# Graph attention on one core: the adjacency's scaling two steps later, a tile's sums inverted in a step of their own

## The chip, the cores and the metric

The kernel runs on one core of a Trainium2 chip. Its time is the device time of one launch in microseconds, the median over several runs. A core has five engines that run on their own and wait for each other by semaphores: TensorE (PE, matrix products into PSUM banks), ScalarE (ACT, activations), VectorE (DVE, elementwise work, reductions, transposes of 32x32 squares), GpSimd (POOL, here one power per tile) and SyncE (SP, which issues all DMAs here). Each engine works through its instructions strictly in the order in which the program issues them, so an instruction that waits holds up all that stand behind it on its engine.

## What is computed

The inputs are `x` (3327 nodes, 512 features), a 0/1 adjacency `adj` (3327 x 3327) and the weights of three linear layers:

```python
q = x @ W_q.T + b_q; k = x @ W_k.T + b_k; v = x @ W_v.T + b_v
z = (q @ k.T) / sqrt(512) * adj
z = where(z == 0, -10000, z)
out = relu(softmax(z, axis=1) @ v)
y = layernorm(x + out)          # over the features, eps 1e-5
```

## The kernel before

Rows go in 26 tiles of 128 (the last one padded), columns in 7 blocks of 512 (the last one has 255). A preparation of some 120 us makes the transposed `x` and `V` as pairs of f16 numbers, high and low half, and the product `A` of the query and key weights. The main loop then goes over pairs of tiles, `p`, and for each over 14 steps `j`, one for each block of the even and of the odd tile. `tile_of(p, j, lag)` gives the tile and block whose first scores came `lag` steps ago; a negative lag looks ahead. Below, step 0 of a tile is the step of its first scores. The steps are an order within each engine, not a common clock: an engine runs ahead or behind as far as its semaphores allow.

What each engine does for a tile, by steps from its first scores (`BLOCKS` is 7):

- TensorE, steps 0 to 6: `scores` of a block, 12 matmuls of G (the tile's rows times A) with the transposed x into one of four banks. It may run ahead of VectorE by `RUN_AHEAD` blocks. Steps 14 to 20 (`LAG_V`): `times_v` of a block, 12 matmuls of the probabilities with V. So every step holds the scores of one tile and the product with V of the tile two before it. `scores` of block 0 waits for `g_low`. In step 11 of a pair `g_columns` makes G of the next pair.
- VectorE, steps 0 to 6: `fill_scores` (L537: bank plus a row constant, times the scaled adjacency `adj_t`; L541: where zero, the fill value) and `minimum` (L548); after block 6 the tile's lowest value becomes `exp_bias` (L552, L554). Steps 8 to 11 (`LAG_T`): `low_halves` (L560) and `turn_squares` (L568) of blocks 0 and 1, 2 and 3, 4 and 5, then 6. Steps 11 and 14: `keep_squares` (L581, four copies). Step 21 (`LAG_N`): `finish_tile`, which sums the exponentials' sums (L587), scales (L589) and inverts them (L591), multiplies the tile's product with V by the inverse (L597), adds the residual (L601) and takes the mean (L604). Step 23: `normalise` (L609). `take_g` writes G's low half (L523), of the odd tile in step 4 of its pair, of the next even tile in step 12; within a step it comes behind the squares' copies.
- ScalarE, steps 7 to 10 (`LAG_E`): `exponentials` (L407) of blocks 0 and 1, 2 and 3, 4 and 5, then 6, and behind each set its `high_halves` (through the copy in L334). The first waits for the bias and for `sums_taken` of the tile two before, since two tiles share a buffer `sums`. Behind them in each step `scale_adj` multiplies one block of the adjacency by a constant in place (also L334), block 0 of each tile after the wait for its load. `take_g` writes G's whole and its high half (L391, L334), first in step 4, last in step 12 of a pair. `square` (L419, L422) comes in step 22.
- SP: the adjacency of a tile is loaded into `adj_t` when the scores of the tile two before are all taken (`load_adj`, one DMA of 1.7 MB). `move_squares` issues 12 DMAs for each of two groups of blocks (0 to 3, 4 to 6) and moves squares of the turned probabilities to `pT`. Store and residual load stand between the two groups.

Seen in VectorE's and ScalarE's round of seven steps, the exponentials of tile t start in the step in which tile t+1 has its first scores, and there `finish_tile` ends tile t-2. `finish_tile` stands last in VectorE's step. A high half of a block waits until the block two before it has been transposed, as there are two buffers `pairs`.

Of the kernel before, what the change touches and what calls it, by code (L numbers as in the profile page):

```python
# [27 lines left out]
P = 128  # L28


def graph_attention_kernel(nc, x, adj, w_q, b_q, w_k, b_k, w_v, b_v, out):
    f32, f16, u32 = mybir.dt.float32, mybir.dt.float16, mybir.dt.uint32
# [9 lines left out]
    BLOCKS = -(-N // BLK)  # L42
# [7 lines left out]
    LAG_E, LAG_T = BLOCKS, BLOCKS + 1  # L50
# [5 lines left out]
    MOVED = 16 * QUADS * (QUADS - 1)  # L56
    KEEP_STEPS = [LAG_T + 3, 2 * BLOCKS]
    LAG_N = LAG_V + BLOCKS


    G_STEP, G_EVEN_STEP, G_ODD_STEP = BLOCKS + 4, BLOCKS + 5, 4
# [12 lines left out]
    with ctx:  # L74
        def sbuf(name, shape, dt):
            return ctx.enter_context(nc.sbuf_tensor(name, shape, dt))

        def sem(name):
            return ctx.enter_context(nc.semaphore(name))
# [14 lines left out]
        y = [sbuf(f"y{i}", [P, D], f32) for i in range(2)]  # L94
# [11 lines left out]
        mins = sbuf("mins", [P, BLOCKS], f32)  # L106
        lowest = sbuf("lowest", [P, 1], f32)
        total = sbuf("total", [P, 1], f32)
        inverse = sbuf("inverse", [P, 1], f32)
        row_sum = sbuf("row_sum", [P, 1], f32)  # L110
        minus_mean = sbuf("minus_mean", [P, 1], f32)
        square_sum = sbuf("square_sum", [P, 1], f32)
# [17 lines left out]
        score_bank, t_bank, o_bank, g_bank = bank[0:4], bank[2:4], bank[4:6], bank[6:8]  # L130
# [31 lines left out]
        sums_taken, total_ready, inverse_ready, out_taken, resid_added = (sem(n) for n in (  # L162
            "sums_taken", "total_ready", "inverse_ready", "out_taken", "resid_added"))
# [12 lines left out]
        def tile_of(p, j, lag):  # L176

            back = j - lag
            q, rest = divmod(back, STEPS)
            odd, b = divmod(rest, BLOCKS)  # L180
            if isinstance(p, int) and p + q < 0:
                return None, odd, b
            return 2 * (p + q) + odd, odd, b
# [12 lines left out]
        def softmax_blocks(p, j, lag):  # L196

            t, odd, i = tile_of(p, j, lag)
            return t, odd, SOFTMAX[i] if exists(t) and i < len(SOFTMAX) else ()
# [7 lines left out]
        def landed(t, odd):  # L207

            return 8 * (t - odd) + 16 * len(pieces(t))
# [3 lines left out]
        def exists(t):  # L213

            return t is not None and (not isinstance(t, int) or t < TILES)
# [3 lines left out]
        def _(sp):  # L219
# [53 lines left out]
            def move_squares(t, odd, g):  # L273

                sp.wait_ge(group_turned[g], t + 1)
                sp.wait_ge(pT_free[g], t + 1)
                for i in range(QUADS):
                    for j in range(QUADS):
                        if i != j:
                            sp.dma_start(*squares(odd, g, i, j)).then_inc(squares_moved[g], 16)  # L280

            def sp_step(p, j):
# [4 lines left out]
                for g, (_, end) in enumerate(GROUPS):  # L287
                    if end - 1 in blocks:
                        move_squares(t, odd, g)
                t, odd, b = tile_of(p, j, LAG_N)  # L290
                if exists(t) and b == 3:
# [40 lines left out]
        def _(act):  # L332
# [13 lines left out]
            def take_v(c, odd):  # L346
                act.wait_ge(v_product, c + 1)
                copy(V[:, bass.ds(c, 1), 0, :].rearrange("p a n -> p (a n)"), o_bank[odd][:, :], V_SCALE / WV_SCALE
                     ).then_inc(v_high, 1)
# [32 lines left out]
            def take_g(p, odd):  # L382

                t = 2 * p + odd
                act.wait_ge(g_product, p + 1)
                wait(act, g_low, t)
                if odd:
                    wait(act, scores_ready, STEPS * p)
                for k in range(KD):
                    col = (k % 2) * 2 * P + odd * P  # L390
                    nc.scalar.activation(g_full[:, k, :], g_bank[k // 2][:, col:col + P], ACT.Identity,  # L391
                                         bias=g_bias[:, k:k + 1], scale=G_SCALE / A_SCALE).then_inc(g_full_ready, 1)
                act.wait_ge(g_full_ready, KD * (t + 1))
                copy(G[odd][:, :, 0, :], g_full[:, :, :]).then_inc(g_high, 1)

            def scale_adj(t, odd, b):
                if b == 0:
                    act.wait_ge(adj_loaded[odd], landed(t, odd))
                cols = slice(b * BLK, b * BLK + width[b])
                copy(adj_t[odd][:, cols], adj_t[odd][:, cols], KAPPA).then_inc(adj_scaled, 1)  # L400
# [27 lines left out]
            take_g(0, 0)  # L428
            take_g(0, 1)
            take_v(TILES - 1, 1)  # L430
            for b in range(BLOCKS):
                scale_adj(0, 0, b)

            def act_step(p, j):
                if j == G_ODD_STEP and not (isinstance(p, int) and (p == 0 or p >= PAIRS)):
                    take_g(p, 1)
                t, odd, blocks = softmax_blocks(p, j, LAG_E)
                for b in blocks:
                    exponentials(t, odd, b)
                for b in blocks:  # L440
                    high_halves(t, odd, b)
                t, odd, b = tile_of(p, j, -BLOCKS)
                if exists(t):
                    scale_adj(t, odd, b)
                t, odd, b = tile_of(p, j, LAG_N)
                if exists(t) and b == 1:
                    square(t, odd)
                if j == G_EVEN_STEP and not (isinstance(p, int) and p + 1 >= PAIRS):
                    take_g(p + 1, 0)
# [13 lines left out]
        def _(dve):  # L463
# [57 lines left out]
            def take_g(t, odd):  # L521
                dve.wait_ge(g_high, t + 1)
                nc.vector.tensor_tensor(G[odd][:, :, 1, :], g_full[:, :, :], G[odd][:, :, 0, :], ALU.subtract  # L523
                                        ).then_inc(g_low, 1)
# [56 lines left out]
                    last = nc.vector.tensor_copy(dst, src)  # L581
                last.then_inc(squares_kept[g], 1)

            def finish_tile(t, odd):

                dve.wait_ge(probs_ready, BLOCKS * (t + 1))
                nc.vector.tensor_reduce(total[:, :], sums[odd][:, :], axis=AX.X, op=ALU.add).then_inc(sums_taken, 1)  # L587
                dve.wait_ge(sums_taken, t + 1)
                nc.vector.tensor_scalar(total[:, :], total[:, :], V_SCALE, None, ALU.mult).then_inc(total_ready, 1)  # L589
                dve.wait_ge(total_ready, t + 1)  # L590
                nc.vector.reciprocal(inverse[:, :], total[:, :]).then_inc(inverse_ready, 1)  # L591
                dve.wait_ge(inverse_ready, t + 1)
                dve.wait_ge(pT_free[-1], t + 2)
                wait(dve, stored[odd], 8 * (t - odd))
                if isinstance(t, int) and t == 0:
                    dve.wait_ge(bv_loaded, 16)
                nc.vector.scalar_tensor_tensor(out=y[odd][:, :], in0=o_bank[odd][:, :], scalar=inverse[:, :],  # L597
                                               in1=bv_rows[:, :], op0=ALU.mult, op1=ALU.add).then_inc(out_taken, 1)
                dve.wait_ge(out_taken, t + 1)
                dve.wait_ge(x_loaded[odd], ALL_X[odd] + landed(t, odd))  # L600
                nc.vector.scalar_tensor_tensor(out=y[odd][:, :], in0=y[odd][:, :], scalar=0.0, in1=x_in[odd][:, :],  # L601
                                               op0=ALU.max, op1=ALU.add, accum_out=row_sum[:, :]).then_inc(resid_added, 1)
                dve.wait_ge(resid_added, t + 1)
                nc.vector.tensor_scalar(minus_mean[:, :], row_sum[:, :], -1.0 / D, None, ALU.mult  # L604
                                        ).then_inc(mean_ready, 1)
# [14 lines left out]
            def dve_step(p, j):  # L620
                now, odd, b = tile_of(p, j, 0)
                if exists(now):
                    fill_scores(now, odd, b)
                before, odd_before, blocks = softmax_blocks(p, j, LAG_T)
                for b_before in blocks:
                    low_halves(before, odd_before, b_before)
                for b_before in blocks:
                    turn_squares(before, odd_before, b_before)
                if exists(now):
                    minimum(now, odd, b)  # L630
                for g, lag in enumerate(KEEP_STEPS):
                    t, odd_t, b_t = tile_of(p, j, lag)
                    if exists(t) and b_t == 0:
                        keep_squares(t, odd_t, g)
                if j == G_ODD_STEP and not (isinstance(p, int) and (p == 0 or p >= PAIRS)):
                    take_g(2 * p + 1, 1)
                if j == G_EVEN_STEP and not (isinstance(p, int) and p + 1 >= PAIRS):
                    take_g(2 * p + 2, 0)
                t, odd, b = tile_of(p, j, LAG_N)
                if exists(t) and b == 0:  # L640
                    finish_tile(t, odd)
                if exists(t) and b == 2:
                    normalise(t, odd)
# [181 lines left out]
```

## Time and profile before

| what | value |
|---|---|
| median of three runs | 1096.46 us (1096.18 to 1096.82) |
| the profiled execution, its own time | 1094.31 us |
| its span, first to last instruction | 1092.5 us |
| TensorE, busy share of the span | 97% |
| VectorE | 80% |
| ScalarE | 40% |
| mean granted TensorE clock, share of full speed | 0.988 |

The profile tells of one execution. Busy time is time in which an engine executes instructions; waiting, branching and issuing DMAs are not counted. In a list of waits, "A <- B" is idle time of A that ended when B signalled. In a view by time, the bracket at a row's end is the idle time ahead of it and what ended it, and "x2" means that two instructions of one kind are merged into the row, whose duration then covers both.

### The profile page before, as it was taken

Reading aid. Unit: us, or ns where it says so; the run is one execution under the profiler, and the core shown is the slowest. Engines: PE = TensorE matmul, PEld = TensorE weight load, DVE = VectorE, ACT = ScalarE, POOL = GpSimd, SP = SyncE. Lnnn points to the kernel's source line nnn. Section 1 sums busy time; section 2 is a strip of 40 time slices with the busy share of each in tenths; the row PEclk is TensorE's granted clock in tenths of the full one; section 3 lists DMA queues with packets and bytes.
Section 4 is the critical chain, followed back from the end, with each engine's and each line's share of the span. In section 5 each row is a group of like instructions: output and inputs, shape, how many; then the busy total and the mean of one; then the engine's idle time right before and its main releaser. Section 6 shows DMA issues by size and latency. Waiting matters only on the chain.

```text
span 1092.5 us, 16537 instructions
## 1 busy us (share of the span) xinstructions
PE 1058.3 (97%) x5348; PEld 624.1 (57%) x5348; DVE 869.0 (80%) x1522; ACT 441.9 (40%) x1026; POOL 15.5 (1%) x34
## 2 busy tenths in 40 slices
PE   7999989999999999999999999999999999999986
PEld 4555544565565655655656556556565565565554
DVE  4662598878978879789789698897896987977992
ACT  3441454245424533454245234542452444424330
POOL 0000000000000000000000000000000000000000
PEclk9998998999999999999999999999999999999998
DMA  5232232323332324233334241333332423324132
GB/s 183 87 86 82 83 96 83 111 59 117 103 108 78 115 84 132 53 107 109 91 96 120 84 131 51 106 108 77 110 116 92 116 64 102 114 71 113 38 77 63
DMA packets 97807, 104.25 MB, mean 95 GB/s; under 512 B 12924, under 2 KB 82812, under 8 KB 94457
## 3 DMA queue, kind: packets, MB, share of 16 engines
q1 hardware_dynamic: 97784, 103.96, 31.9%
q8 instruction: 13, 0.21, 0.1%
q14 instruction: 10, 0.08, 0.0%
HBM read 61.32 MB, written 6.81 MB: 62 GB/s over the span
## 4 chain that ended last, share of the span: by engine, by line
issue 99%; POOL 0%; POOLq 0%; DVE 0%
POOL rstd L328 0%; POOLq L326 0%; POOLq L328 0%; DVE y L609 0%; POOL identity L320 0%; POOL identity L324 0%; POOLq L324 0%; POOL eps L322 0%; POOL minus_half L321 0%; POOLq L812 0%
## 5 line engine op out<-in xcount | busy, mean ns | idle before, releaser
L660 PE MATMUL bank<-xT,G 128*128 128x512 f16 (+1 forms) x728 | 265.7, 365 | 15.5 <-DVE G L523 15.5
L661 PE MATMUL bank<-xT,G 128*128 128x512 f16 (+1 forms) x728 | 265.4, 365 | 0.0
L662 PE MATMUL bank<-xT,G 128*128 128x512 f16 (+1 forms) x728 | 265.4, 364 | 0.0
L660 PE MATMUL bank<-V,pT 128*128 128x512 f16 x676 | 257.1, 380 | 4.9 <-DMA pT<-probs 4.9
L407 ACT ACTIVATE probs<-probs,exp_bias 128x512 f32<-128x512 f32 (+1 forms) x182 | 123.5, 680 | 336.4 <-DVE total L587 318.7
L661 PE MATMUL bank<-V,pT 128*128 128x512 f16 x676 | 257.0, 380 | 0.0
L662 PE MATMUL bank<-V,pT 128*128 128x512 f16 x676 | 257.0, 380 | 0.0
L537 DVE SCALAR_TENSOR_TENSOR probs<-bank,r_all,adj_t 128x512 f32<-128x512 f32 (+1 forms) x182 | 128.8, 708 | 67.9 <-PE bank L662 65.0
L568 DVE STREAM_TRANSPOSE probs<-pairs 128x512 uint32<-128x512 uint32 x156 | 161.6, 1117 | 0.0
L334 ACT ACTIVATE adj_t<-adj_t 128x512 f32<-128x512 f32 (+1 forms) x182 | 100.2, 583 | 114.5 <-DMA adj_t<-in_adj_dram 114.5
L560 DVE TENSOR_TENSOR pairs<-probs,pairs 128x512 f16<-128x512 f32 x156 | 105.8, 732 | 36.4 <-ACT pairs L334 36.1
L660 PEld LDWEIGHTS bank<-V,pT 128*128 128x128 f16 x676 | 97.6, 144 | 58.4 <-DMA pT<-probs 5.4
L662 PEld LDWEIGHTS bank<-V,pT 128*128 128x128 f16 x676 | 97.3, 144 | 49.3 <-issue 1.0
L541 DVE SCALAR_TENSOR_TENSOR probs<-probs 128x512 f32<-128x512 f32 (+1 forms) x182 | 119.0, 654 | 6.3
L661 PEld LDWEIGHTS bank<-V,pT 128*128 128x128 f16 x676 | 97.4, 144 | 46.4 <-issue 0.8
L548 DVE TENSOR_REDUCE mins<-probs 128x1 f32<-128x512 f32 (+1 forms) x182 | 115.3, 634 | 10.4 <-DVE probs L568 6.5
L660 PEld LDWEIGHTS bank<-xT,G 128*128 128x128 f16 x728 | 71.3, 98 | 90.1 <-DVE G L523 11.0
L661 PEld LDWEIGHTS bank<-xT,G 128*128 128x128 f16 x728 | 71.4, 98 | 76.2 <-issue 0.6
L662 PEld LDWEIGHTS bank<-xT,G 128*128 128x128 f16 x728 | 71.3, 98 | 75.3 <-issue 0.8
L334 ACT ACTIVATE pairs<-probs 128x512 f16<-128x512 f32 x156 | 109.8, 764 | 8.3 <-DVE probs L568 8.3
L581 DVE COPY pT<-probs 32x512 f32<-32x512 f32 (+1 forms) x208 | 86.3, 415 | 2.3 <-DVE probs L568 0.2
L662 PE MATMUL bank<-xT,A 128*128 (+1 forms) x208 | 56.7, 273 | 0.0
(70 smaller groups left out, 783.2 us busy)
## 6 DMA issues: line engine op xcount, KB each, us to landing
adj_t<-in_adj_dram SPq DMA_DIRECT2D x25, 1663.5 KB, 6.9
pT<-probs SPq DMA_DIRECT2D x312, 64.0 KB, 2.0
pT<-probs SPq DMA_DIRECT2D x312, 48.0 KB, 1.9
x_in<-in_x_dram SPq DMA_DIRECT2D x50, 256.0 KB, 2.6
out_dram<-y SPq DMA_DIRECT2D x25, 256.0 KB, 2.1
adj_t<-in_adj_dram SPq DMA_DIRECT2D x1, 1455.6 KB, 8.2
probs<-in_L_gnn_W_q_dram SPq DMA_DIRECT2D x4, 256.0 KB, 4.5
adj_t<-in_L_gnn_W_v_dram SPq DMA_DIRECT2D x4, 256.0 KB, 5.6
```

The lines of the kernel that those rows point to most:

```text
L334: return nc.scalar.activation(dst, src, ACT.Copy, scale=scale)
L407: nc.scalar.activation(probs[odd][:, cols], probs[odd][:, cols], ACT.Exp, bias=exp_bias[odd][:, :], scale=-FILL, accum_out=sums[odd][:, b: ...
L537: nc.vector.scalar_tensor_tensor(out=u, in0=score_bank[SCORE_BANK[BLOCKS * odd + b]][:, 0:w], scalar=r_all[:, bass.ds(t, 1)], in1=adj_t[od ...
L541: nc.vector.scalar_tensor_tensor(out=u, in0=u, scalar=0.0, in1=u, op0=ALU.is_equal, op1=ALU.subtract).then_inc(filled, 1)
L548: nc.vector.tensor_reduce(mins[:, b:b + 1], probs[odd][:, cols], axis=AX.X, op=ALU.min).then_inc(block_min, 1)
L560: nc.vector.tensor_tensor(own[:, 0:width[b], 1], probs[odd][:, b * BLK:b * BLK + width[b]], own[:, 0:width[b], 0], ALU.subtract).then_inc( ...
L568: nc.vector.transpose(turned.rearrange("p (q n c) -> p c q n", q=QUADS, n=Q), words.rearrange("p (c q n) -> p c q n", q=QUADS, n=Q)).then_ ...
L581: last = nc.vector.tensor_copy(dst, src)
L660: nc.tensor.matmul(dst, lhs[0], rhs[0], start=(j == 0), stop=False)
L661: nc.tensor.matmul(dst, lhs[0], rhs[1], start=False, stop=False)
L662: return nc.tensor.matmul(dst, lhs[1], rhs[0], start=False, stop=(j == n - 1))
```

## The change

`scale_adj` is called on ScalarE for the block whose scores come 5 steps later (`LAG_A` is -5) where it was 7 steps; so before the loop only five blocks of tile 0 are scaled instead of seven, and each later block two steps later. On VectorE the first part of `finish_tile` becomes a function of its own, `sum_up`, called in step 15 of a tile (`LAG_S` is 15) instead of step 21, ahead of any `finish_tile` of the same step. `inverse` gets two buffers, for even and odd tiles.

```diff
--- before.py
+++ after.py
@@ -56,6 +56,8 @@
     MOVED = 16 * QUADS * (QUADS - 1)
     KEEP_STEPS = [LAG_T + 3, 2 * BLOCKS]
     LAG_N = LAG_V + BLOCKS
+    LAG_S = LAG_T + BLOCKS
+    LAG_A = 2 - BLOCKS
 
 
     G_STEP, G_EVEN_STEP, G_ODD_STEP = BLOCKS + 4, BLOCKS + 5, 4
@@ -106,7 +108,7 @@
         mins = sbuf("mins", [P, BLOCKS], f32)
         lowest = sbuf("lowest", [P, 1], f32)
         total = sbuf("total", [P, 1], f32)
-        inverse = sbuf("inverse", [P, 1], f32)
+        inverse = [sbuf(f"inverse{i}", [P, 1], f32) for i in range(2)]
         row_sum = sbuf("row_sum", [P, 1], f32)
         minus_mean = sbuf("minus_mean", [P, 1], f32)
         square_sum = sbuf("square_sum", [P, 1], f32)
@@ -428,7 +430,7 @@
             take_g(0, 0)
             take_g(0, 1)
             take_v(TILES - 1, 1)
-            for b in range(BLOCKS):
+            for b in range(-LAG_A):
                 scale_adj(0, 0, b)
 
             def act_step(p, j):
@@ -439,7 +441,7 @@
                     exponentials(t, odd, b)
                 for b in blocks:
                     high_halves(t, odd, b)
-                t, odd, b = tile_of(p, j, -BLOCKS)
+                t, odd, b = tile_of(p, j, LAG_A)
                 if exists(t):
                     scale_adj(t, odd, b)
                 t, odd, b = tile_of(p, j, LAG_N)
@@ -581,20 +583,23 @@
                     last = nc.vector.tensor_copy(dst, src)
                 last.then_inc(squares_kept[g], 1)
 
-            def finish_tile(t, odd):
+            def sum_up(t, odd):
 
                 dve.wait_ge(probs_ready, BLOCKS * (t + 1))
                 nc.vector.tensor_reduce(total[:, :], sums[odd][:, :], axis=AX.X, op=ALU.add).then_inc(sums_taken, 1)
                 dve.wait_ge(sums_taken, t + 1)
                 nc.vector.tensor_scalar(total[:, :], total[:, :], V_SCALE, None, ALU.mult).then_inc(total_ready, 1)
                 dve.wait_ge(total_ready, t + 1)
-                nc.vector.reciprocal(inverse[:, :], total[:, :]).then_inc(inverse_ready, 1)
+                nc.vector.reciprocal(inverse[odd][:, :], total[:, :]).then_inc(inverse_ready, 1)
+
+            def finish_tile(t, odd):
+
                 dve.wait_ge(inverse_ready, t + 1)
                 dve.wait_ge(pT_free[-1], t + 2)
                 wait(dve, stored[odd], 8 * (t - odd))
                 if isinstance(t, int) and t == 0:
                     dve.wait_ge(bv_loaded, 16)
-                nc.vector.scalar_tensor_tensor(out=y[odd][:, :], in0=o_bank[odd][:, :], scalar=inverse[:, :],
+                nc.vector.scalar_tensor_tensor(out=y[odd][:, :], in0=o_bank[odd][:, :], scalar=inverse[odd][:, :],
                                                in1=bv_rows[:, :], op0=ALU.mult, op1=ALU.add).then_inc(out_taken, 1)
                 dve.wait_ge(out_taken, t + 1)
                 dve.wait_ge(x_loaded[odd], ALL_X[odd] + landed(t, odd))
@@ -636,6 +641,9 @@
                     take_g(2 * p + 1, 1)
                 if j == G_EVEN_STEP and not (isinstance(p, int) and p + 1 >= PAIRS):
                     take_g(2 * p + 2, 0)
+                t, odd, b = tile_of(p, j, LAG_S)
+                if exists(t) and b == 0:
+                    sum_up(t, odd)
                 t, odd, b = tile_of(p, j, LAG_N)
                 if exists(t) and b == 0:
                     finish_tile(t, odd)
```

## Rows read from the trace of the kernel before

**Rows 1.** The page, part 1: busy time, share of the span, instructions.
```profile
PE 1058.3 (97%) x5348; PEld 624.1 (57%) x5348; DVE 869.0 (80%) x1522; ACT 441.9 (40%) x1026; POOL 15.5 (1%) x34
```

**Rows 2.** Waits, whole span: us in total, times, longest.
```profile
ACT probs L407 <- DVE total L587: 318.7, 24, 15.2
ACT adj_t L334 <- DMA adj_t<-in_adj_dram: 114.5, 24, 8.3
...
DVE pairs L560 <- ACT pairs L334: 36.1, 19, 5.1
```

**Rows 3.** Waits of TensorE from 200 us on.
```profile
PE bank L660 <- DVE G L523: 8.5, 11, 2.8
```

**Rows 4.** VectorE in time: start us, us, engine, line, operation, tiles.
```profile
534.79 0.15 DVE L554 TENSOR_SCALAR exp_bias<-lowest 128x1 f32<-128x1 f32 x1
537.24 0.75 DVE L537 SCALAR_TENSOR_TENSOR probs<-bank,r_all,adj_t 128x512 f32<-128x512 f32 x1 [2.30 <-PE bank L662]
...
541.08 0.16 DVE L587 TENSOR_REDUCE total<-sums 128x1 f32<-128x7 f32 x1
...
541.86 0.75 DVE L597 SCALAR_TENSOR_TENSOR y<-bank,inverse,bv_rows 128x512 f32<-128x512 f32 x1 [0.23 <-DVE inverse L591]
...
543.65 0.75 DVE L537 SCALAR_TENSOR_TENSOR probs<-bank,r_all,adj_t 128x512 f32<-128x512 f32 x1
...
548.72 0.73 DVE L537 SCALAR_TENSOR_TENSOR probs<-bank,r_all,adj_t 128x512 f32<-128x512 f32 x1
...
552.87 1.39 DVE L560 TENSOR_TENSOR pairs<-probs,pairs 128x512 f16<-128x512 f32 x2 [2.69 <-ACT pairs L334]
...
557.42 0.74 DVE L537 SCALAR_TENSOR_TENSOR probs<-bank,r_all,adj_t 128x512 f32<-128x512 f32 x1
...
562.48 0.74 DVE L537 SCALAR_TENSOR_TENSOR probs<-bank,r_all,adj_t 128x512 f32<-128x512 f32 x1
...
567.99 0.69 DVE L523 TENSOR_TENSOR G<-g_full,G 128x512 f16<-128x512 f32 x1
```

**Rows 5.** ScalarE in time, the same stretch.
```profile
541.34 0.72 ACT L407 ACTIVATE probs<-probs,exp_bias 128x512 f32<-128x512 f32 x1 [15.14 <-DVE total L587]
...
550.12 0.63 ACT L334 ACTIVATE adj_t<-adj_t 128x512 f32<-128x512 f32 x1 [5.96 <-DMA adj_t<-in_adj_dram]
```

**Rows 6.** TensorE in time, around two waits for G.
```profile
567.72 0.38 PE L662 MATMUL bank<-V,pT 128*128 128x512 f16 x1
568.83 0.39 PE L660 MATMUL bank<-xT,G 128*128 128x512 f16 x1 [0.72 <-DVE G L523]
569.05 0.38 PE L661 MATMUL bank<-xT,G 128*128 128x512 f16 x1
...
1007.64 0.38 PE L662 MATMUL bank<-V,pT 128*128 128x512 f16 x1
1010.83 0.39 PE L660 MATMUL bank<-xT,G 128*128 128x512 f16 x1 [2.81 <-DVE G L523]
```

**Rows 7.** VectorE in time, last pair of tiles.
```profile
994.96 1.36 DVE L560 TENSOR_TENSOR pairs<-probs,pairs 128x512 f16<-128x512 f32 x2 [5.15 <-ACT pairs L334]
```

**Rows 8.** First pair: TensorE in time, VectorE by windows (us, busy, count).
```profile
166.58 0.61 PE L660 MATMUL bank<-xT,G 128*128 128x512 f16 x1 [6.96 <-DVE G L523]
...
142.70:166.50 23.80, 23.14 (x35) 0.92 0.27 78
```

**Rows 9.** The end: VectorE, ScalarE, SP, TensorE in time, then a window.
```profile
1045.81 0.15 DVE L554 TENSOR_SCALAR exp_bias<-lowest 128x1 f32<-128x1 f32 x1
...
1047.89 0.73 ACT L407 ACTIVATE probs<-probs,exp_bias 128x512 f32<-128x512 f32 x1 [12.01 <-DVE total L587]
...
1057.28 7.67 SPq L280 DMA_DIRECT2D pT<-probs  x12
...
1066.44 0.65 PE L660 MATMUL bank<-V,pT 128*128 128x512 f16 x1 [4.92 <-DMA pT<-probs]
...
1063.84:1070.67 6.83, 4.23 (x10) 1.69 (x11) 4.70 (x14) 1.11 (x3) 0.55 (x1) 0.50 0.51 144
```

## The prediction

> **What bounds the kernel now.** I read the page first: TensorE is busy for 97% of the span [rows 1], and in the main loop its matmuls of 512 columns start 0.22 us apart [rows 6], which is 512 columns at 2.4 GHz. So only what shortens TensorE's pauses can shorten the kernel. The waits of all engines come next. They look tempting at the wrong place: ScalarE waits 318.7 us for VectorE's sum of a tile and 114.5 us for the adjacency's load, while VectorE waits only 36.1 us for ScalarE [rows 2]. The reader should turn from there to TensorE's own waits after 200 us: 11 waits for G's low half, 8.5 us together [rows 3], and one for the moved squares, at the end [rows 9]. One wait of 6.96 us stands at the beginning [rows 8]. There is nothing else. The profile ends idle time at a modelled end of a matmul, so a pause costs more than its idle time: from 567.72 to 568.83 is 1.11 us, less the 0.22 of a pitch is 0.89 lost, where the row gives 0.72 idle [rows 6]. With 0.17 more for each, the eleven cost 8.5 + 11 x 0.17 = **10.4 us**.
>
> Then one pair of tiles in order of time, to see what is late there. It is a chain with four links, in the half of the pair where even tiles are scored and the exponentials of the odd tile before run.
> 1. The tile's bias is ready at 534.94, but the first exponential starts at 541.34, just after the sum of the tile two before [rows 4, 5]. Line by line: `exponentials` waits for `sums_taken`, which `finish_tile` gives late in VectorE's step.
> 2. The two high halves after it are written, and then ScalarE waits 5.96 us for the adjacency, until 550.12 [rows 5]. Behind this scaling stand the exponentials of blocks 2 and 3 and their high halves.
> 3. VectorE's low halves of blocks 2 and 3 wait 2.69 us for them, to 552.87 [rows 4].
> 4. VectorE has no other pause for ScalarE from there to G's low half, which starts at 567.99; TensorE, which had ended its work, starts on it at 568.83 [rows 4, 6].
> The last pair tells that the chain is real: VectorE's wait is 5.15 there and TensorE's idle time 2.81 [rows 6, 7]. The wait is 2.46 longer and the idle time 2.09 longer, so most of it goes through.
>
> **The change part by part.** *Sums.* Three small VectorE instructions leave the step in which they hold up the exponentials. They took from 541.08 to 541.86, 0.78 us, of which 0.23 was idle [rows 4]. They come back 6 steps earlier for their tile, which is one step later in VectorE's round of seven, at 0.55 us. So a round costs 0.2 us less or, where the next scores aren't there yet, up to 0.55 us more in that round. Their own wait for `probs_ready` costs nothing: the tile's last exponentials stand several steps earlier on ScalarE. The second buffer of the inverse costs nothing. The first exponential can now start at 534.94 instead of 541.34, 6.4 us earlier.
>
> *Scaling.* The same seven instructions a tile are issued, each two steps later, so nothing is added; no DMA moves, since the load waits on SP for `scores_taken` and behind the moves of the squares, and neither looks at the scaling. In ScalarE's step 1 of the round the blocks 2 and 3 have no load in front of them. What replaces the wait is `high_halves` of block 2, which needs VectorE's transpose of block 0. Both transposes that it and block 3 need lie ahead of the minimum and the sums in VectorE's step, which will end at about 548.5. Even if the second ended with the step, its high half, as long as an exponential (0.72), would be there at 549.2, and VectorE comes for the pair after two instructions of 0.75, at 549.9 or later. So 0.7 us are left at least, some 1.6 more likely, and link 3 goes. The scaling of the next tile's first block now stands behind the high halves of blocks 4 and 5, which follow the transposes of VectorE's next step, at about 554; the load has landed by 550.12, so it waits no more. VectorE needs the scaled block five steps later, some 25 us.
>
> *VectorE's round without link 3.* Its scores' steps start at 537.24, 543.65, 548.72, 557.42 and 562.48, and G's low half at 567.99 [rows 4]. The new spacings: 6.41 - 0.78 = 5.63; 5.07 + 0.55 = 5.62; 8.70 - 2.69 = 6.01; 5.06; 5.51. From 537.24, where VectorE waits for TensorE as before, G starts at 565.1 and is done at about 565.8. TensorE wants it at 567.72 + 0.22 = 567.94. **The margin is 2.0 us**, or 1.4 if the sum's saving in the first step is lost. G's low half had no idle time in front of it [rows 4], so the high half was ready before, and it comes earlier too, as the work ahead of it does. The whole 0.89 goes here, and by the same chain the losses of the other ten pauses: 10.4 us. In the other half of a pair the columns of the next G stand in front of TensorE's scores and give VectorE time; no pause is there now, and 0.6 us of sums in another step makes none.
>
> *The beginning.* The 6.96 us stay [rows 8]: VectorE is busy 23.14 of 23.80 us before G's low half, so a faster ScalarE gives nothing, and the tiles 0 and 1 wait for no sums. Price: 0.
>
> *The end.* TensorE stands 4.92 us until the last tile's squares have landed; SP issues them from 1057.28 [rows 9]. The last tile's exponentials start at 1047.89 where the bias was ready at 1045.96, so up to 1.9 us could be won, and nothing at least, as VectorE has copies and the finish of a tile in between. I take 0.9, the middle. The clock granted is half (1.2 of 2.4 GHz) for 6.83 us from 1063.84 [rows 9], and TensorE resumes inside this stretch. What starts 0.9 earlier there runs at half speed, and 0.45 us are won.
>
> The Trainium skill ("TensorE: Matmul & The Clock Gate", "What's actually happening") has the chip look at TensorE's activity on a beat of its own, not tied to the kernel, so that one and the same pause can lower the clock or not by where it falls; by it the time would be the forecast's or that of the rival "clock kept" below, and length alone would not decide. The trace does not settle it: its pauses that kept the clock and those that lost it are in order of length.
>
> *Sum:* 10.4 + 0.45 = 10.8 us. The profiled execution took 1094.31 (its span 1092.5), which gives 1083.5; the median of the runs is 2.15 above it, and from it I forecast **1085.7 us**, 1.0% faster.
>
> **The rivals.**
> - *Clock kept at the end.* The clock stayed whole through a pause of 3.19 us (1007.64 to 1010.83) and fell in the last one, 4.92 idle [rows 6, 9]; a last pause of some 4.0 lies between. If it stays, the whole 0.9 counts, and the matmuls from 1066.44 to 1070.67 at half speed no longer cost 4.23/2 = 2.1: 10.4 + 0.9 + 2.1 = 13.4, **1083.1 us**. I hold the pause for nearer to the longer one. Chance 0.12.
> - *Part of the margin is eaten.* ScalarE's high halves now follow VectorE's transposes closely; if VectorE waits at blocks 2 to 5 for them by 2 us and more, the ten small pauses stay and only the last pair's, idle 2.81 plus 0.17, goes, with 0.45 at the end: 3.4 us, **1093.0 us**. Against it: the 0.7 to 1.6 us left above. Chance 0.09.
> - *Hidden anyway.* ScalarE is no bound, and its waits are not TensorE's. If G's low half is late by VectorE's own work alone, nothing moves: **1096.5 us**. Against it speaks the last pair, where both waits grow together [rows 6, 7]. Chance 0.05.
> - *Slower: the load blocks G.* ScalarE works in order, and behind the wait for the adjacency now stand block 6's exponential and high half and the odd tile's G (not more than six exponentials' time, 4.3 us). TensorE starts to wait when G's low half starts later than 567.1, so when the load lands after 562.8. It had landed by 550.12, and the longest wait for it was 8.3 us instead of 5.96 [rows 2, 5]: 10 us of room at worst. Were it later than that by 2 us in each of 11 pairs, 22 us would be lost in place of 10.4: **1108 us**. Chance 0.04.
>
> **How the numbers follow.** The forecast has 0.70. A run of this kernel can tell about 0.2% from no change, 2.2 us. Faster by more: the forecast, the clock kept, most of the part: 0.90. Within: 0.06. Slower: 0.04. The low end, 1082.6, takes in the clock kept; the high end, 1089.5, takes in a half of the pauses staying. The forecast's own range is 1084.5 to 1087.5: the end's 0 to 1.9 us at half value, and a pause or two left.
>
> **What would show it.** ScalarE's wait for VectorE's sum gone from the list, and its wait for the adjacency under 15 us of 114.5; what it waits for instead are the bias and the transposes. VectorE's wait for ScalarE's high halves from 36.1 to under 8. TensorE's waits for G from 11 after 200 us to none, each pair shorter by what its pause cost. The pause of 7 us at the beginning unchanged, and one of about 4 at the end with the clock at half. Wrong it would be by a new wait in the list of TensorE's, above all for scores taken or for squares, or by G still late with VectorE's pauses gone.

## The result, and the profile after

The changed kernel takes 1081.74 us (median of four runs, 1079.94 to 1082.65) where the kernel before takes 1096.32 (1092.39 to 1096.82). The ratio is 0.9873, with a 95% interval of 0.9846 to 0.9899: 1.3% faster. The forecast was 1085.7 us with a range from 1082.6, so the direction and the mechanism came out and the time lies 0.9 us below the range. The profiled execution took 1082.37 us, its span is 1080.6.

The list of waits of the changed kernel over the whole span (us in total, times, longest):

```profile
ACT probs L409 <- DVE exp_bias L556: 209.0, 26, 11.3
ACT pairs L336 <- DVE probs L570: 198.7, 99, 7.0
...
PE bank L668 <- DVE G L525: 6.9, 1, 6.9
...
PE bank L668 <- DMA pT<-probs: 3.2, 1, 3.2
```

Against [rows 2] both waits of ScalarE are gone, and no row for the adjacency's load is left. In their place stand the two that the prediction named: the bias and the transposes. ScalarE stands idle for 407.7 us in these two rows, and TensorE waits for none of it behind the first pair of tiles. VectorE's wait for the high halves, 36.1 us, has no row any more. TensorE has one wait for G left, that of the beginning; the eleven of [rows 3] are gone.

VectorE in time in the same round of the same pair as [rows 4], in the profile of the changed kernel:

```profile
532.48 0.15 DVE L556 TENSOR_SCALAR exp_bias<-lowest 128x1 f32<-128x1 f32 x1
534.94 0.75 DVE L539 SCALAR_TENSOR_TENSOR probs<-bank,r_all,adj_t 128x512 f32<-128x512 f32 x1 [2.30 <-PE bank L670]
...
538.78 0.75 DVE L602 SCALAR_TENSOR_TENSOR y<-bank,inverse,bv_rows 128x512 f32<-128x512 f32 x1
...
540.58 0.75 DVE L539 SCALAR_TENSOR_TENSOR probs<-bank,r_all,adj_t 128x512 f32<-128x512 f32 x1
...
545.63 0.14 DVE L589 TENSOR_REDUCE total<-sums 128x1 f32<-128x7 f32 x1
545.81 0.15 DVE L591 TENSOR_SCALAR total<-total 128x1 f32<-128x1 f32 x1
546.00 0.16 DVE L593 RECIPROCAL inverse<-total 128x1 f32<-128x1 f32 x1
546.16 0.75 DVE L539 SCALAR_TENSOR_TENSOR probs<-bank,r_all,adj_t 128x512 f32<-128x512 f32 x1
546.95 0.69 DVE L543 SCALAR_TENSOR_TENSOR probs<-probs 128x512 f32<-128x512 f32 x1
547.56 1.34 DVE L562 TENSOR_TENSOR pairs<-probs,pairs 128x512 f16<-128x512 f32 x2
...
552.05 0.75 DVE L539 SCALAR_TENSOR_TENSOR probs<-bank,r_all,adj_t 128x512 f32<-128x512 f32 x1
...
557.14 0.73 DVE L539 SCALAR_TENSOR_TENSOR probs<-bank,r_all,adj_t 128x512 f32<-128x512 f32 x1
...
562.63 0.69 DVE L525 TENSOR_TENSOR G<-g_full,G 128x512 f16<-128x512 f32 x1
```

The low halves of blocks 2 and 3 at 547.56 have no bracket: where VectorE waited 2.69 us, it waits for nothing. The three sums stand one step later. The steps of scores are 5.64, 5.58, 5.89 and 5.09 us apart, and G's low half starts 5.49 after the last; the prediction had 5.63, 5.62, 6.01, 5.06 and 5.51.

ScalarE in time in this round of the changed kernel:

```profile
532.67 0.72 ACT L409 ACTIVATE probs<-probs,exp_bias 128x512 f32<-128x512 f32 x1 [8.57 <-DVE exp_bias L556]
...
535.87 0.72 ACT L409 ACTIVATE probs<-probs,exp_bias 128x512 f32<-128x512 f32 x1
...
544.38 0.79 ACT L336 ACTIVATE pairs<-probs 128x512 f16<-128x512 f32 x1 [7.00 <-DVE probs L570]
545.34 0.79 ACT L336 ACTIVATE pairs<-probs 128x512 f16<-128x512 f32 x1 [0.16 <-DVE probs L570]
...
551.59 0.61 ACT L336 ACTIVATE adj_t<-adj_t 128x512 f32<-128x512 f32 x1
```

The first exponential comes 0.04 us after the bias, not 6.4 us after it as in [rows 4, 5]. Blocks 2 and 3 follow at once, then ScalarE waits 7.00 us for VectorE's transpose, and it is still 1.4 us early: the second high half ends at 546.13, VectorE wants the pair at 547.56. The scaling of the next tile's first block, the last row, has no wait in front of it.

TensorE in time in the changed kernel, at the place of the pause of [rows 6] and at the end:

```profile
565.42 0.38 PE L670 MATMUL bank<-V,pT 128*128 128x512 f16 x1
565.64 0.38 PE L668 MATMUL bank<-xT,G 128*128 128x512 f16 x1
...
1051.60 0.38 PE L670 MATMUL bank<-V,pT 128*128 128x512 f16 x1
1055.17 0.65 PE L668 MATMUL bank<-V,pT 128*128 128x512 f16 x1 [3.19 <-DMA pT<-probs]
```

Two windows, the first from the fall of the clock inside that pause (us, then busy time of PE, PEld, DVE, ACT, POOL with counts, granted clock, DMA share, GB/s):

```profile
1054.60:1058.02 3.42, 2.85 (x7) 1.21 (x8) 2.41 (x8) 1.11 (x3) 0.04 (x1) 0.50 0.62 191
1058.02:1070.00 11.98, 11.98 (x57) 7.97 (x56) 0.55 (x1) 0.00 (x0) 0.51 (x1) 1.00 0.22 62
```

At 565.64 the scores follow the product with V after one pitch of 0.22 us; the pause of 1.11 us is gone, and G had been ready since 563.3, 2.3 us earlier. At the end the pause is 3.19 us idle instead of 4.92, and the stretch at half clock (1.2 GHz) is 3.42 us long instead of 6.83 [rows 9], and TensorE works in it for 2.85 us instead of 4.23.

The last tile's exponentials and moves in the changed kernel, VectorE, ScalarE and SP in time:

```profile
1035.51 0.15 DVE L556 TENSOR_SCALAR exp_bias<-lowest 128x1 f32<-128x1 f32 x1
...
1035.70 0.73 ACT L409 ACTIVATE probs<-probs,exp_bias 128x512 f32<-128x512 f32 x1 [10.47 <-DVE exp_bias L556]
...
1046.01 7.67 SPq L282 DMA_DIRECT2D pT<-probs  x12
```

From the bias to the first move are 10.50 us; before they were 11.47 (1045.81 to 1057.28, [rows 9]).

### The profile page after: what moved, and what is told of

Its sections match the earlier page's. It is cut to its first block, busy times and chain, and to the rows that moved or that the text cites. A ratio compares the mean times of both kernels' runs of the same rounds, so it can differ in the third digit from the quotient of the medians.

```text
span 1080.6 us, 16547 instructions
## 1 busy us (share of the span) xinstructions
PE 1056.0 (98%) x5348; PEld 625.0 (58%) x5348; DVE 863.8 (80%) x1522; ACT 451.0 (42%) x1026; POOL 16.8 (2%) x34
## 4 chain that ended last, share of the span: by engine, by line
issue 99%; POOL 0%; POOLq 0%; DVE 0%
POOL rstd L330 0%; POOLq L328 0%; DVE y L614 0%; POOLq L330 0%; POOL identity L322 0%; POOL identity L326 0%; POOLq L326 0%; POOL eps L324 0%; POOL minus_half L323 0%; POOLq L820 0%
## 5 line engine op out<-in xcount | busy, mean ns | idle before, releaser
L336 ACT ACTIVATE pairs<-probs 128x512 f16<-128x512 f32 x156 | 118.7, 784 | 199.2 <-DVE probs L570 198.7
L550 DVE TENSOR_REDUCE mins<-probs 128x1 f32<-128x512 f32 (+1 forms) x182 | 115.1, 633 | 10.4 <-DVE probs L570 6.5
```

The lines of the kernel that those rows point to most:

```text
L336: return nc.scalar.activation(dst, src, ACT.Copy, scale=scale)
L550: nc.vector.tensor_reduce(mins[:, b:b + 1], probs[odd][:, cols], axis=AX.X, op=ALU.min).then_inc(block_min, 1)
```

## The experiments

**The kernel before, once more.** The same text as the kernel before, run 35 times with those made beside it, each with its mean granted clock.

> The kernel before, once more, with the granted clock of each run. Theory A (the forecast's sum was right but for the run it was made against): the runs above 1096 us and those near 1092 to 1094 differ in how long TensorE's clock is halved, so the mean clock is lower by some 0.003 where the time is longer by 3 us. Theory B: runs differ by pauses, at one and the same clock; then the mean clock stays at 0.988 in all. Either way 1092 to 1097 us.

Its 12 own runs have a median of 1094.6 us and a ratio of 0.9997 (0.9984 to 1.0009). All 35 together: median 1095.14, from 1091.99 to 1099.03. The longest has the lowest mean clock (0.986), the shortest the highest (0.992); the 13 at 0.987 average 1095.7, the 4 at 0.990 average 1093.2. The slope is 0.75 us for 0.001 and the correlation -0.65. So theory A holds in part: the mean clock goes with the time, but runs of one and the same clock still spread over 3.3 us (at 0.987) and 3.7 us (at 0.989). What the forecast needed to know is in the first number: its base, 1096.46 from three runs, was above what the kernel mostly takes, and the profiled execution, at 1094.31, was not an early one but a usual one.

**The sums alone.** The changed kernel with the old scaling:

```diff
-    LAG_A = 2 - BLOCKS
+    LAG_A = -BLOCKS
```

> The sums move as in the change, the scaling stays 7 steps ahead. If the adjacency's wait alone holds the chain (theory A), the exponentials of blocks 0 and 1 start 6 us earlier and nothing follows from it, since blocks 2 and 3 still wait for the load: VectorE's waits for the high halves stay near 36 us, TensorE's 11 waits for G stay near 8.5 us, and only the end's pause is 1 to 2 us shorter: 1094 to 1096 us. If the late sum alone is the cause (rival), the full gain comes here: 1082 us.

1093.37 us (12 runs), ratio 0.9988, interval 0.9974 to 1.0002: no gain that can be told, 0.6 us below the range expected. The waits of this kernel:

```profile
ACT adj_t L336 <- DMA adj_t<-in_adj_dram: 230.5, 24, 14.9
...
DVE pairs L562 <- ACT pairs L336: 38.6, 20, 6.0
...
PE bank L668 <- DVE G L525: 15.2, 12, 6.9
```

The exponentials start early, and ScalarE then stands in front of the load for twice as long, 230.5 us where it was 114.5 [rows 2]. The time at which blocks 2 and 3 follow doesn't move, VectorE's wait is 38.6 where it was 36.1, and all TensorE's waits for G stay. The rival, that the late sum is the cause, falls. The end's pause is 3.9 us of idle time instead of 4.92.

**The scaling alone.** The kernel before with the changed `scale_adj` calls:

```diff
+    LAG_A = 2 - BLOCKS
...
-            for b in range(BLOCKS):
+            for b in range(-LAG_A):
                 scale_adj(0, 0, b)
...
-                t, odd, b = tile_of(p, j, -BLOCKS)
+                t, odd, b = tile_of(p, j, LAG_A)
```

> The scaling moves as in the change, the sums stay in the tile's last step. Theory A: the exponentials still start 6 us late but the next two follow at once, so VectorE's wait at blocks 2 and 3 goes, and with it all 11 waits of TensorE for G after 200 us; the last tile's exponentials stay late, so the end's pause stays near 4.9 us of idle time: about 1084 us, 10 us of the gain, against 1082 with both. If both parts are needed (rival), part of the 8.5 us stays and the time is above 1088.

1083.27 us (6 runs), ratio 0.9903 (0.9882 to 0.9923). Its waits:

```profile
ACT probs L408 <- DVE total L588: 324.9, 24, 14.9
...
PE bank L661 <- DVE G L524: 6.9, 1, 6.9
...
PE bank L661 <- DMA pT<-probs: 4.2, 1, 4.2
...
DVE pairs L561 <- ACT pairs L335: 0.4, 2, 0.2
```

The costliest wait of the kernel before, 318.7 us for the sums, is there in full (324.9), and all eleven pauses of TensorE are gone. The scaling alone gives nearly the whole gain. The rival falls. One part of the expectation missed: the end's pause was to stay near 4.9 us of idle time, and it is 4.2.

**Both parts again.** The changed kernel, on the same chip as these three.

> The changed kernel once more, for its ratio to the kernel before on the same chip and its clock run by run. 1080 to 1083 us, ratio 0.987. If theory A on the runs holds, its runs differ by the length of the halved stretches, and its mean clock is some 0.003 above that of the kernel before.

1082.42 us (6 runs, 1080.51 to 1082.71), ratio 0.9884 (0.9864 to 0.9904), which is 12.7 us of the 1095.48 measured beside it. The sums add 0.85 us to the scaling alone by the medians and 2.1 by the ratios, whose intervals overlap: a gain of one or two microseconds that these runs don't tell from none. The traces show its place, the end's pause, 3.2 us of idle time instead of 4.2. The mean clock is 0.990 to 0.992, some 0.003 above that of the kernel before, as expected; the two runs at 0.992 took 1080.5 and 1080.6 us, the other four 1082.2 to 1082.7.

**One step instead of two.**

```diff
-    LAG_A = 2 - BLOCKS
+    LAG_A = 1 - BLOCKS
```

> The changed kernel with the scaling only one step later instead of two (LAG_A = 1 - BLOCKS). If it matters only that the wait for the load no longer stands in front of the exponentials of blocks 2 and 3 (theory A), it now stands behind their high halves, where ScalarE comes about when the load lands: ScalarE waits for the adjacency a few us in all, TensorE's waits for G stay gone, time as the changed kernel, 1081 to 1083 us. If two steps are needed (rival), VectorE's waits for high halves come back at blocks 4 and 5 and some of the 8.5 us with them: 1085 or more.

1083.55 us (4 runs), ratio 0.9898 (0.9883 to 0.9913). The adjacency's wait is 26.9 us in 22 waits, and TensorE's list is that of the changed kernel, one wait for G of 6.9 us. This is theory A, half a microsecond above the time expected; the second step removes a wait whose cost these runs can't tell from nothing. The ratios of this and the changed kernel overlap.

**One step ahead of its use.**

```diff
-    LAG_A = 2 - BLOCKS
+    LAG_A = 6 - BLOCKS
```

> The changed kernel with the scaling as late as the order of the instructions lets it be, one step ahead of its use (LAG_A = 6 - BLOCKS). ScalarE then writes the scaled block after high halves that follow VectorE's transposes, so VectorE's first fill of a block can wait for the scaling. Theory A: a few tenths of a us in up to four steps of a round, inside the margin of 2 us before G, so TensorE's pauses stay gone and the time is 1081 to 1084 us. Rival, that lateness of the scaling is paid at once: VectorE's waits for the adjacency's scaling over 30 us in all and TensorE's waits for G above 8 us again: 1090 us or more.

1085.28 us (4 runs), ratio 0.9917 (0.9901 to 0.9932). Two rows of its waits:

```profile
DVE probs L539 <- ACT adj_t L336: 20.3, 51, 1.2
...
PE bank L668 <- DVE G L525: 9.5, 1, 9.5
```

VectorE now waits 51 times for a scaled block, 20.3 us in all, and TensorE pauses after 200 us for none of it: the margin takes it. But in the first pair, where VectorE has no margin, the one pause grows from 6.9 to 9.5 us. At the end the pause is 3.8 us instead of 3.2, and the stretch at half clock is 6.82 us long there instead of 3.42. So the kernel takes 3.0 us more than the changed one, whose ten runs have a median of 1082.3 (on another chip; by the ratios 3.6). Both expectations were wide of it: the wait is between the two, and its price is paid in a place that neither named.

**G of the first pair early.** To see what bounds the beginning, and whether the changed kernel can be bettered. The first cut is of ScalarE's step, the other two are of VectorE's:

```diff
-                if j == G_EVEN_STEP and not (isinstance(p, int) and p + 1 >= PAIRS):
+                if j == (G_STEP if isinstance(p, int) and p == 0 else G_EVEN_STEP) and not (
+                        isinstance(p, int) and p + 1 >= PAIRS):
                     take_g(p + 1, 0)
...
                     turn_squares(before, odd_before, b_before)
+                if isinstance(p, int) and p == 0 and j == G_STEP:
+                    take_g(2, 0)
                 if exists(now):
                     minimum(now, odd, b)
...
-                if j == G_EVEN_STEP and not (isinstance(p, int) and p + 1 >= PAIRS):
+                if j == G_EVEN_STEP and not (isinstance(p, int) and (p == 0 or p + 1 >= PAIRS)):
                     take_g(2 * p + 2, 0)
```

> In the first pair alone, ScalarE makes G of the next even tile in step 11 instead of 12, and VectorE writes its low half in step 11, ahead of the minimum and the squares' copies. Theory: the pause of 6.9 us at the beginning is TensorE waiting for this one subtraction, and VectorE is busy all the while; with the subtraction some 4 us earlier the pause is under 4 us, and TensorE may pause once more for the copies of the squares. 1077 to 1080 us. Rival: VectorE's work is the bound of this stretch, whichever order it has, so the pause only moves to the scores of the next blocks: within 1 us of the changed kernel.

1077.54 us (5 runs), ratio 0.9851 (0.9837 to 0.9864). TensorE in time in this kernel:

```profile
158.46 0.27 PE L673 MATMUL bank<-xT,G 128*128 128x255 f16 x1
161.20 0.39 PE L671 MATMUL bank<-xT,G 128*128 128x512 f16 x1 [2.47 <-DVE G L526]
...
163.03 0.63 PE L672 MATMUL bank<-xT,G 128*128 128x512 f16 x1
```

Two windows of it (columns as above):

```profile
158.73:162.40 3.67, 1.20 (x6) 0.60 (x7) 3.47 (x7) 1.56 (x3) 0.00 (x0) 1.00 0.31 73
162.40:165.81 3.41, 3.41 (x10) 1.26 (x8) 3.28 (x7) 0.00 (x0) 0.00 (x0) 0.50 0.33 83
```

The pause is 2.47 us instead of 6.9. The first matmuls after it are at the whole clock (0.39 us against the 0.61 of [rows 8]), but 1.2 us later the clock falls to half for 3.41 us, so the clock gives nothing back here and the gain is the pause's. TensorE pauses for nothing else in its place: the order of the work set this pause, not its amount.

**The last moves by two engines.** The 12 DMAs of the last tile's first group, six of them by GpSimd (with a semaphore of their own, for which TensorE waits as well; GpSimd's last two powers come behind them):

```diff
                     for j in range(QUADS):
-                        if i != j:
+                        if i != j and not (isinstance(t, int) and t == LAST and g == 0 and i >= POOL_QUADS):
                             sp.dma_start(*squares(odd, g, i, j)).then_inc(squares_moved[g], 16)
...
+            pool.wait_ge(group_turned[0], TILES)
+            pool.wait_ge(pT_free[0], TILES)
+            for i in range(POOL_QUADS, QUADS):
+                for j in range(QUADS):
+                    if i != j:
+                        pool.dma_start(*squares(1, 0, i, j)).then_inc(last_moved, 16)
```

> The last tile's 12 moves of squares of the first group are issued by two engines, 6 by SP and 6 by GpSimd, instead of all by SP at 0.64 us each. Theory: the end's pause is this serial issue (7.7 us) behind the last transpose; halved, TensorE waits at most 1 us, and the clock does not fall: 1077 to 1079 us. Rival: GpSimd issues slower than SP (about 1 us each, and its landing is later), so the pause shrinks by 1 to 2 us only: 1080 us.

1078.77 us (4 runs), ratio 0.9862 (0.9847 to 0.9877). GpSimd and TensorE in time:

```profile
1044.97 3.43 POOL L343 DMA_DIRECT2D pT<-probs  x6 [1.56 <-DVEq L590]
...
1050.24 0.38 PE L685 MATMUL bank<-V,pT 128*128 128x512 f16 x1
1052.20 0.41 PE L683 MATMUL bank<-V,pT 128*128 128x512 f16 x1 [1.58 <-DVE pT L598]
```

GpSimd issues its six in 3.43 us, no slower than SP, so the rival's reason falls; TensorE still waits 1.58 us, where at most 1 was expected. No stretch at half clock follows while TensorE works. What ends the pause is not the moves any more but VectorE's copies of squares, which stand behind the last transposes. So the serial issue was the end's bound, and the next one leaves 1.6 us of idle time.

**Both edits together.**

> The changed kernel with the edits of the two runs before together: G of the first pair's next even tile early, and the last moves issued by two engines. They lie 880 us apart and touch different pauses, so their gains should add: 4.7 and 3.5 us below 1082.3, 1074 us, with a pause of some 2.5 us idle at the beginning and of 1.6 at the end, the latter for the squares' copies of VectorE. If instead the clock's halved stretches decide (rival), the sum may be off by up to 2 us either way.

1074.94 us (4 runs), ratio 0.9825 (0.9795 to 0.9856). The pauses are 2.46 and 1.54 us of idle time, as expected. Against the 1082.3 us of the changed kernel, which ran on another chip, the two edits give 4.8 and 3.5 us alone and 7.4 together; by the ratios, each to the kernel before on its own chip, these are 3.6, 2.4 and 6.5. Either way the gains add, within the intervals.

**And the copies early.** The last tile's first group is copied two steps earlier:

```diff
-                    if exists(t) and b_t == 0:
+                    if exists(t) and b_t == 0 and not (g == 0 and isinstance(t, int) and t == LAST):
                         keep_squares(t, odd_t, g)
+                if isinstance(p, int) and p == PAIRS and j == 2:
+                    keep_squares(LAST, 1, 0)
```

> The same, and VectorE copies the last tile's first group of squares right after its transposes, two steps earlier, so that these copies no longer end the pause. The end's pause should go whole, 1.6 us of idle time, with no stretch at half clock: 1072 us, against 1082.4 for the changed kernel and 1094 for the one before. Rival: the moves' landing, held back by GpSimd's issue until 1048.4 and 2 us of landing, then ends the pause just as late: within 0.5 us of the run with both ends alone.

1071.97 us (5 runs, 1070.0 to 1073.03), ratio 0.9791 (0.9765 to 0.9817), which is 2.1% below the kernel before. TensorE's waits for G and for squares in this kernel are down to one:

```profile
PE bank L688 <- DVE G L541: 2.5, 1, 2.5
```

The pause at the end is gone, and the time is the 1072 us expected. So the landing of the moves was no second bound just as late, as the rival had it.

## Why the prediction was right and wrong

*The chain of four links: right, and shown by parts.* Scaling alone breaks link 2 and takes links 3 and 4 with it; the sums alone move link 1, and link 2 takes over what was won. So the first link, though it had the longest wait, carried nothing to TensorE while the second stood. The prediction drew them in one chain and didn't say which of the two edits would be enough.

*The pairs, 10.4 us: right.* All eleven pauses are gone. The margin is 2.3 us where 2.0 was worked out (its own terms, 567.94 less 565.1 and 0.69, give 2.2), and the five spacings are within 0.12 us of theirs.

*The beginning, 0: right*, for this change. That VectorE is busy all the while was read correctly, but not that it is the order of its work that makes the pause.

*The end, 0.45 us: this is the step that failed, a term of the sum that was mis-sized; it measured 2.4 us.* It had two parts, and both were low. The pause itself was to shrink by 0.9 us, "the middle" between 0 and 1.9; it shrank by 1.73. The two partial kernels show idle times of 3.9 us (sums alone) and 4.2 (scaling alone) against 4.92, and 3.2 with both, so their shares of about 1.0 and 0.75 add. The sums' share lies between the bias and the moves, 11.47 us before and 10.50 after. VectorE in time there, before and then after:

```profile
1050.14 1.39 DVE L560 TENSOR_TENSOR pairs<-probs,pairs 128x512 f16<-128x512 f32 x2 [0.25 <-ACT pairs L334]
...
1054.43 0.75 DVE L560 TENSOR_TENSOR pairs<-probs,pairs 128x512 f16<-128x512 f32 x1 [0.20 <-ACT pairs L334]
```

```profile
1038.92 1.36 DVE L562 TENSOR_TENSOR pairs<-probs,pairs 128x512 f16<-128x512 f32 x2
...
1042.59 1.35 DVE L562 TENSOR_TENSOR pairs<-probs,pairs 128x512 f16<-128x512 f32 x2
```

The three instructions leave the place ahead of the first low halves and come back, for the next tile, between the two sets of transposes, which leaves 0.2 us; the other 0.7 stands at the two short waits for ScalarE's high halves, 0.33 and 0.37 us from start to start. The scaling's share was not in the prediction at all, for the prediction took the bias's time as given. From the bias to the last matmul ahead of the pause it is 15.33 us before and 15.45 with the sums alone, but 16.09 with the scaling alone and with both: relative to TensorE the bias itself is ready 0.76 us earlier. Then "what starts 0.9 earlier there runs at half speed": the stretch at half speed took 2.85 us of TensorE's work instead of 4.23, which is 0.7 us won, not half of the pause's gain lost. Together 2.4 us in place of 0.45; the 0.7 was not to be had from the pause's length, as the next paragraph shows. From the first scores behind the first pause to the last matmul the profiles give 918.6 and 905.9 us, 12.7 less: 10.3 of the pairs, 1.73, 0.7, and 0.1 back for the first halved stretch.

*"I hold the pause for nearer to the longer one": this reason was wrong.* It compared a pause of 3.19 us from start to start, 2.81 of it idle, with one of 4.92 idle; and the pause came out at 3.19 us idle, nearer to the one that kept the clock. The rival "clock kept" did not come all the same, but the stretch was halved in length, and not by the length of the pause: behind 3.9 us of idle time it is 6.83 us long (sums alone), behind 4.2 us it is 3.41 (scaling alone), as the windows of the two profiles show (us, busy times, clock):

```profile
1063.74:1070.57 6.83, 5.59 (x14) 2.20 (x15) 3.53 (x11) 1.11 (x3) 0.55 (x1) 0.50 0.49 139
```

```profile
1054.89:1058.30 3.41, 3.09 (x8) 1.28 (x9) 2.21 (x8) 0.93 (x3) 0.00 (x0) 0.50 0.63 193
```

Two profiles of one and the same kernel say it more directly. Behind the pause at the beginning, 6.96 and 6.93 us idle, the kernel before ran at half clock for 6.82 us in its first profile and for 10.24 in the second:

```profile
162.72:169.54 6.82, 2.96 (x8) 1.04 (x9) 5.22 (x12) 1.30 (x3) 0.00 (x0) 0.50 0.31 76
```

```profile
161.60:171.84 10.24, 5.96 (x15) 2.16 (x16) 6.25 (x14) 2.80 (x6) 0.00 (x0) 0.50 0.46 127
```

And the prediction's order of pauses, the short ones keeping the clock, does not hold over the runs either: 2.47 us idle at the beginning of the kernel with the first pair's G early was followed by a stretch at half clock, 2.81 us in [rows 6] was not. This fits the Trainium skill ("TensorE: Matmul & The Clock Gate", "What's actually happening"), by which the looking is not tied to the kernel; which beat decided in each run was not tested.

*The absolute time.* The gain from profile to profile is 1094.31 - 1082.37 = 11.9 us against 10.8, an error of 1.1. The parts behind the first pause miss by more, 12.7 against 10.8; the whole misses by less because in the changed kernel's profile that pause ended 0.7 us later (at 167.31 against 166.58). The other 2.8 us of the miss are not of the change: no run shows the 2.15 us as a property of the kernel. The forecast added to the profiled execution the 2.15 us by which the three runs' median lay above it; the changed kernel's median lies 0.6 below its profiled execution. The 35 runs of the kernel before show that such a distance comes with the run and not with the kernel, and two profiles of the changed kernel show one way: the second ran at the whole clock from 80 to 120 us, where the first has a mean of 0.91, and took 1.8 us less in all, although it stayed at half clock for 10.24 us behind the first pause, the first only for 6.82. By the ratio measured with the most runs, 0.9884, the change is worth 12.7 us.

*The rivals.* "Part of the margin is eaten" and "hidden anyway" did not come. For "slower: the load blocks G", the room was there: with one step less the wait for the load comes back, 26.9 us of it, and does not reach TensorE. Nor does a scaling just one step ahead, but for 2.6 us in the first pair.

## What to carry to other kernels

Before adding up an engine's waits, follow one round in time until a pause of the engine that sets the end, and ask of each link whether the next would hold the work anyway: here 318.7 us of waits were worth one or two microseconds at most, and 114.5 us were worth ten. A load's wait belongs behind the work that others are waiting for, and one step was enough. A pause that stands once, at the beginning or the end, can cost nearly as much as eleven small ones together, and here the order and the issuing engine of a few instructions took most of it away.

## What the runs showed of the hardware

- The stretch at half clock (1.2 of 2.4 GHz) after a pause at the end was 6.83 or 3.41 us long in these kernels, without order by the pause's length (3.2 and 4.2 us idle: 3.41; 3.8, 3.9 and 4.92: 6.83), and there was none behind 1.58 us idle, nor behind the 2.81 of [rows 6]. At the beginning 2.47 us idle was followed by 3.41 us at half clock, which began only 1.2 us after TensorE had resumed, and one and the same pause of 6.9 us by 6.82 or 10.24.
- Issuing is what a group of small moves costs: SP spends 7.67 us on 12 DMAs, 0.64 each, where a DMA takes 2.0 us from issue to landing; six of twelve given to GpSimd, which took 3.43 us for its six, made the last pause 1.6 us shorter and left no stretch at half clock behind it, worth 2.4 us by the ratios and 3.5 by the medians.
- One and the same kernel ran from 1091.99 to 1099.03 us over 35 runs, its mean clock from 0.992 to 0.986.
